# Adapter chain, 8 batches: steps four to six in another order, one layer-1 weight loaded in 32-row blocks

## The edit

The lists of every compute engine are written anew for steps four to six, and the loop starts at t = 6. Layer 1's weight of batch 6 comes in blocks, as those of batches 1, 2, 3, 5 and 7 do. The row units of batch 4 use three banks in place of one. Layer 0 of batch 4 uses ps_wt[1]. The last sweep of layer 2 waits for its weight's rest in two halves. Within a step, the turning and rounding of layer 1's weight moves from step t-1 to step t. The helper `turned` follows `ROWS`, so `load_w1`, `w1_turn`, `w1_round` and `w1_rest` act for batch 6, and its `row_*` calls do nothing.

```diff
         def layer0_bank(b):
-            return flat(ps_wt[1]) if b in (2, 3) else ps_20[:]
+            return flat(ps_wt[1]) if b in (2, 3, 4) else ps_20[:]
...
-        ROWS = (0, 4, 6)
+        ROWS = (0, 4)
...
-        def row_bank():
-            return ps_wt[1][:]
+
+        ROW_BANKS = {4: (0, 2, 1, 2)}
+
+        def row_bank(b, k):
+            return ps_wt[ROW_BANKS[b][k]][:]
...
             b_rest(3)
             w1_rest(2, 0)
             w1_rest(2, 1)
+            b_rest(4)
             w2_rest(2, 0)
             w2_rest(2, 1)
             w1_rest(3, 0)
-            for t in range(4, NB):
+            w1_rest(3, 1)
+            b_rest(5)
+            w2_rest(3, 0)
+            w2_rest(3, 1)
+            for t in range(6, NB):
+                w2_rest(t - 2, 0)
+                w2_rest(t - 2, 1)
+                w1_rest(t - 1, 0)
                 w1_rest(t - 1, 1)
                 b_rest(t)
-                w2_rest(t - 1, 0)
-                w2_rest(t - 1, 1)
-                w1_rest(t, 0)
+            w2_rest(LAST - 1, 0)
+            w2_rest(LAST - 1, 1)
+            w1_rest(LAST, 0)
             w1_rest(LAST, 1)
             w2_rest(LAST, 0)
 
...
                     before(act, m3_ok, C * b + c - 1)
+                    if c < 2 and b + 1 in ROW_BANKS:
+
+                        parts = [k for k in range(C) if ROW_BANKS[b + 1][k] == 2 * c]
+                        act.wait_ge(row_lo, C * (rows1(b + 1) - 1) + parts[-1] + 1)
                     nc.scalar.activation(sign_bank(c), mask_raw[b % 3][:, c], ACT.Identity,
                                          scale=coeff_two[:, b:b + 1], bias=coeff_neg[:, b:b + 1]).then_inc(cs_ok, 1)
...
             x1_out(2)
+            x_round(0, 3)
+            signs(0, [3])
+            a_round(3)
             x_round(2, 1)
-            signs(0, [3])
             b_round(3)
-            x_round(0, 3)
-            a_round(3)
+            x_round(1, 2)
             w1_round(2, 0)
-            x_round(1, 2)
             w1_round(2, 1)
             h_round(3)
             x3_copy(1)
             signs(1, range(C))
+            b_round(4)
+            x1_out(3)
+            x_round(0, 4)
+            x_round(2, 2)
+            a_round(4)
             w2_round(2, 0)
-            x1_out(3)
             w2_round(2, 1)
-            x_round(2, 2)
+            x_round(1, 3)
             w1_round(3, 0)
+            signs(2, [0])
             w1_round(3, 1)
-            for t in range(4, NB):
+            signs(2, [1])
+            h_round(4)
+            x3_copy(2)
+            signs(2, [2, 3])
+            b_round(5)
+            x_round(0, 5)
+            x1_out(4)
+            a_round(5)
+            x_round(2, 3)
+            w2_round(3, 0)
+            row_round(4, 0)
+            row_round(4, 1)
+            w2_round(3, 1)
+            row_round(4, 2)
+            x_round(1, 4)
+            row_round(4, 3)
+            signs(3, range(C))
+            h_round(5)
+            x3_copy(3)
+            w2_round(4, 0)
+            x1_out(5)
+            x_round(2, 4)
+            w2_round(4, 1)
+            for t in range(6, NB):
                 x_round(0, t)
                 a_round(t)
                 row_round(t - 1, 3)
-                signs(t - 2, [0])
+                w1_round(t - 1, 0)
                 x_round(1, t - 1)
+                w1_round(t - 1, 1)
                 b_round(t)
-                signs(t - 2, range(1, C))
-                w2_round(t - 1, 0)
-                w2_round(t - 1, 1)
+                signs(t - 2, range(C))
                 row_round(t, 0)
                 h_round(t)
-                w1_round(t, 0)
                 x3_copy(t - 2)
-                w1_round(t, 1)
                 row_round(t, 1)
+                w2_round(t - 1, 0)
                 x1_out(t)
                 x_round(2, t - 1)
                 row_round(t, 2)
-            signs(LAST - 1, [0, 1])
+                w2_round(t - 1, 1)
+            w1_round(LAST, 0)
+            w1_round(LAST, 1)
             x_round(1, LAST)
-            signs(LAST - 1, [2, 3])
+            signs(LAST - 1, range(C))
+            x3_copy(LAST - 1)
             w2_round(LAST, 0)
             w2_round(LAST, 1)
-            x3_copy(LAST - 1)
-            signs(LAST, [0, 1])
             x_round(2, LAST)
-            signs(LAST, [2, 3])
+            signs(LAST, range(C))
             x3_copy(LAST)
...
+            a_rest(3)
             x_rest(2, 1)
-            m3_add(0, [3])
-            x_rest(0, 3)
-            a_rest(3)
             w1_turn(2, half[0])
+            x_rest(1, 2)
             w1_turn(2, half[1])
+            x3_out(1)
             dve.wait_ge(bias3_ld, 16)
             y_out(0)
-            x_rest(1, 2)
-            x3_out(1)
             h_rest(3)
-            m3_add(1, [0, 1])
+            b_turn(4)
+            m3_add(1, range(C))
+            x2_out(2)
             w2_turn(2, half[0])
-            m3_add(1, [2])
-            x2_out(2)
+            x_rest(0, 4)
+            x_rest(2, 2)
             w2_turn(2, half[1])
-            m3_add(1, [3])
+            a_rest(4)
+            y_out(1)
+            x_rest(1, 3)
             w1_turn(3, half[0])
             w1_turn(3, half[1])
-            for t in range(4, NB):
+            x3_out(2)
+            m3_add(2, [0, 1])
+            h_rest(4)
+            b_turn(5)
+            m3_add(2, [2, 3])
+            x2_out(3)
+            w2_turn(3, half[0])
+            x_rest(0, 5)
+            x_rest(2, 3)
+            a_rest(5)
+            w2_turn(3, half[1])
+            row_rest(4, 0)
+            row_rest(4, 1)
+            y_out(2)
+            row_rest(4, 2)
+            x_rest(1, 4)
+            row_rest(4, 3)
+            m3_add(3, [0])
+            x3_out(3)
+            m3_add(3, [1, 2, 3])
+            x2_out(4)
+            b_turn(6)
+            h_rest(5)
+            w2_turn(4, half[0])
+            w2_turn(4, half[1])
+            for t in range(6, NB):
                 x_rest(2, t - 2)
                 row_rest(t - 1, 2)
                 x_rest(0, t)
                 a_rest(t)
                 row_rest(t - 1, 3)
-                b_turn(t)
-                m3_add(t - 2, [0])
+                w1_turn(t - 1, half[0])
+                w1_turn(t - 1, half[1])
                 x_rest(1, t - 1)
                 y_out(t - 3)
-                m3_add(t - 2, [1])
-                w2_turn(t - 1, half[0])
-                m3_add(t - 2, [2])
+                if t > 6:
+                    b_turn(t)
+                m3_add(t - 2, [0])
                 x3_out(t - 2)
-                w2_turn(t - 1, half[1])
-                m3_add(t - 2, [3])
+                m3_add(t - 2, [1, 2, 3])
                 x2_out(t - 1)
-                w1_turn(t, half[0])
                 row_rest(t, 0)
                 h_rest(t)
-                w1_turn(t, half[1])
                 row_rest(t, 1)
+                w2_turn(t - 1, half[0])
+                w2_turn(t - 1, half[1])
             x_rest(2, LAST - 1)
...
-                    n = C * (rows1(b) - 1) + k
                     pe.wait_ge(w1_rows_ld[k], 16 * rows1(b))
-                    before(pe, row_lo, n)
+                    bank = ROW_BANKS[b][k]
+                    if bank in ROW_BANKS[b][:k]:
+
+                        pe.wait_ge(row_lo, C * (rows1(b) - 1) + ROW_BANKS[b].index(bank) + 1)
+                    elif bank == 1:
+
+                        pe.wait_ge(x_ok[1], 5)
+                    else:
+
+                        pe.wait_ge(m3_ok, C * (b - 2) + (C - 1 if bank == 0 else C))
                     for c in range(C):
                         part = as_loaded(w1_raw[b % 2])[:, k, c * P:(c + 1) * P]
-                        last = nc.tensor.transpose(row_bank()[:, c, :], part, ident[:])
+                        last = nc.tensor.transpose(row_bank(b, k)[:, c, :], part, ident[:])
                     last.then_inc(row_tp, 1)
...
                 pe.wait_ge(x_lo_ok[0], b + 1)
-                if b == 3:
+                if b in (3, 4):
                     pe.wait_ge(x_ok[1], b)
-                elif b > 3:
+                elif b > 4:
                     pe.wait_ge(x_ok[3], b - 1)
...
-                pe.wait_ge(*((unit_lo, W2 + C) if b == 0 else (w2_lo_ok, 2 * b)))
-                sweep(layer2_bank(b), x_hi[2], w2_lo, closes=True).then_inc(mm[2], 1)
+                for h, (a, e) in enumerate(halves):
+
+                    pe.wait_ge(*((unit_lo, W2 + C) if b == 0 else (w2_lo_ok, 2 * b if b == LAST else 2 * b - 1 + h)))
+                    last = sweep(layer2_bank(b), x_hi[2], w2_lo, range(a, e), closes=True)
+                last.then_inc(mm[2], 1)
...
-            layer1(1)
-            x3_turn(0)
+            layer1(1, lambda: x3_turn(0))
             a_turn(3)
+            x0_turn(3)
             x2_turn(1)
             layer3(0)
             x1_turn(2)
-            x0_turn(3)
             layer2(1)
             layer0(3, lambda: x3_turn(1))
             layer1(2)
             x0_turn(4)
```

(114 more changed lines are left out.)

## The computation

```python
A, Bw = lora_A_w[ids0], lora_B_w[ids0]                       # rank 16
x = x + (einsum('bsd,od->bso', x, base_weight) + base_bias
         + einsum('bsr,bor->bso', einsum('bsd,brd->bsr', x, A), Bw))
x = x + einsum('bsi,boi->bso', x, weight1[ids1])             # 512 x 512 of each batch
x = x + einsum('bij,bkj->bik', x, weight2[ids2])             # 512 x 512 of each batch
x = x + einsum('bsi,oi->bso', x, W) + b + einsum('bsi,bio->bso', x, 2*mask - 1) * coeff
```

## Baseline

| | |
|---|---|
| time, median of 3 runs | 158.02 us (157.5 to 158.62) |
| the profiled execution | 158.24 us |
| its span | 156.1 us |
| TensorE matmuls (PE) | 139.2 us busy, 89% |
| TensorE weight loads (PEld) | 103.5 us, 66% |
| VectorE (DVE) | 105.2 us, 67% |
| ScalarE (ACT) | 96.8 us, 62% |
| GpSimd (POOL) | 71.9 us, 46% |
| DMA | 32.94 MB, mean 211 GB/s |

### One profiled run, no edit

How to read it: one execution, slowest core, us unless ns; L and a number is a source line. 1 busy time by engine, 2 the same in 40 slices (tenths; PEclk the granted TensorE clock), 3 DMA queues, 4 the chain that set the end, 5 groups by cost and what they waited for, 6 DMA issues and landing times.

```text
span 156.1 us, 2440 instructions
## 1 busy us (share of the span) xinstructions
PE 139.2 (89%) x700; PEld 103.5 (66%) x700; DVE 105.2 (67%) x175; ACT 96.8 (62%) x149; POOL 71.9 (46%) x46
## 2 busy tenths in 40 slices
PE   6789999999798897886979999999879999998893
PEld 6568877887466772664965877488655875674571
DVE  0378718966829598749464796779464894988721
ACT  4486809687936778944563957595573849657310
POOL 1322211798733839945600469745600489505000
PEclk9999999999999999998799999999999999999999
DMA  5789999999999999999999999999999850010011
GB/s 153 251 275 363 226 231 307 209 289 210 214 315 198 197 210 308 198 265 358 246 206 206 313 251 210 375 274 213 217 333 205 212 191 2 0 67 0 0 71 68
DMA packets 37447, 32.94 MB, mean 211 GB/s; under 512 B 2552, under 2 KB 28152, under 8 KB 37434
## 3 DMA queue, kind: packets, MB, share of 16 engines
q1 hardware_dynamic: 36528, 31.86, 86.3%
q10 hardware_dynamic: 826, 0.66, 1.8%
q0 software_dynamic: 80, 0.26, 0.8%
HBM read 30.68 MB, written 2.10 MB: 210 GB/s over the span
## 4 chain that ended last, share of the span: by engine, by line
SPq 32%; PE 26%; DVE 15%; issue 12%; DMA 7%; ACT 6%; ACTq 0%; DVEq 0%
SPq L269 13%; PE ps L912 10%; DMA w_own<-in_L_cond_weight_dram 6%; SPq L295 5%; DVE w_t L608 5%; SPq L248 3%; DVE m L657 3%; SPq L231 3%; PE ps_xt L796 3%; SPq L240 2%; SPq L257 2%; ACT b_stack L454 2%; PE ps L841 2%; PE ps L834 2%; PE ps L836 2%
## 5 line engine op out<-in xcount | busy, mean ns | idle before, releaser
L361 POOL TENSOR_TENSOR w_lo<-w_t,w_hi 128x1024 fp32r<-128x1024 f32 x23 | 54.5, 2385 | 24.2 <-ACT w_hi L430 24.2
L430 ACT ACTIVATE w_hi<-w_t 128x1024 fp32r<-128x1024 f32 x24 | 25.2, 1058 | 15.9 <-DVE w_t L608 14.3
L599 DVE TENSOR_TENSOR x_lo<-ps_xt,x_hi 128x512 fp32r<-128x512 f32 x24 | 16.4, 685 | 22.8 <-ACT x_hi L419 22.7
L373 POOL TENSOR_TENSOR b_stack<-b_t,b_stack 32x512 fp32r<-32x512 f32 x8 | 12.5, 1566 | 40.6 <-ACT b_stack L454 40.6
L912 PE MATMUL ps<-m,x_t 128*128 128x512 f32 x56 | 26.0, 598 | 0.9 <-ACT x_t L424 0.9
L471 ACT ACTIVATE ps_wt<-m,coeff_neg,coeff_two 128x512 f32<-128x512 int32 x32 | 24.2, 775 | 3.4 <-DVE m L657 2.7
L657 DVE TENSOR_TENSOR m<-ps_wt,w_t 128x512 f32<-128x512 f32 x32 | 21.1, 668 | 4.6 <-ACT ps_wt L471 4.5
L796 PE MATMUL ps_xt<-ident,x_n 128*128 128x128 f32 x128 | 20.0, 281 | 3.6 <-DVE x_lo L599 1.1
L608 DVE STREAM_TRANSPOSE w_t<-w_own 128x512 f32<-128x512 f32 x32 | 20.5, 682 | 2.6 <-DMA w_own<-in_L_cond_weight_dram 2.6
L796 PEld LDWEIGHTS ps_xt<-ident,x_n 128*128 128x128 f32 x128 | 15.3, 145 | 10.0 <-issue 5.6
L419 ACT ACTIVATE x_hi<-ps_xt 128x512 fp32r<-128x512 f32 x24 | 14.2, 595 | 11.3 <-PE ps_xt L796 11.3
(11 more groups left out here) (97 smaller groups left out, 234.7 us busy)
## 6 DMA issues: line engine op xcount, KB each, us to landing
w_own<-in_L_cond_weight_dram SPq DMA_DIRECT2D x40, 256.0 KB, 7.7
m<-in_mask_Bx4096x_ik_dram SPq DMA_DIRECT2D x32, 256.0 KB, 6.1
base_raw<-in_L_cond_weight_dram SPq DMA_DIRECT2D x16, 256.0 KB, 7.7
w_own<-in_L_cond_weight_dram SPq DMA_DIRECT2D x4, 512.0 KB, 6.0
x_n<-in_x_dram SPq DMA_DIRECT2D x7, 256.0 KB, 6.7
out_dram<-y_n SPq DMA_DIRECT2D x7, 256.0 KB, 6.9
base_raw<-_L_cond_base_weight_dram SPq DMA_DIRECT2D x4, 256.0 KB, 4.4
w_raw<-in_L_cond_W_dram SPq DMA_DIRECT2D x4, 256.0 KB, 8.6
```

The source lines that it names most:

```text
L361: nc.gpsimd.tensor_tensor(lo[:, a:e], t_[:, a:e], hi[:, a:e].bitcast(F32), ALU.subtract).then_inc(lo_ok, 1)
L430: nc.scalar.activation(dst[:, a:e], src[:, a:e], ACT.Copy).then_inc(ok, 1)
L599: nc.vector.tensor_tensor(xl(l, b)[:], xt_bank(l)[:], xh(l, b)[:].bitcast(F32), ALU.subtract).then_inc(x_lo_ok[l], 1)
```

## Timing with the edit

Run time went down by 3.1%.

The kernel takes 154.19 us (median of 5 launches, 152.76 to 156.72) where the kernel before took 158.62 us beside it. The ratio is 0.969, with a 95% interval of 0.963 to 0.976, so 3.1% less. The profiled execution took 155.12 us with a span of 153.0 us (before 158.24 and 156.1).

What follows compares the result with a forecast made beforehand. TensorE was taken to bound the kernel where the change acts. From 158.0 us, 3 us for the sixth step and 2 us for steps four and five gave 153; the prediction was 153.5 us, range 151 to 157.5.

Steps and rivals of the forecast that it cites:

- TensorE is the bound, with one long wait for a transfer near 70 us: Around steps four and six: TensorE's matmuls busy 7.61 to 9.93 of 10 us; a layer-2 weight's wait ends near 69.6 us.
- Steps four and five give 2 us: Same work, smaller gaps: layer 0's 1.6 us wait and much of the wait around 70 us go; estimated 2 us.
- The sixth step gives 3 us, all on the path, and GpSimd stays out of it: Sixteen transposes (2.45 us) and about half of 3.0 us idle go; GpSimd's 9.5 us stays below a 15.6 us step.
- The strongest way to the other side: Steps five to seven: TensorE waits some 2 us each for GpSimd's four serial pieces, 160 us; slower by over 1%: 0.09.
- The slower transfer of batch 6's blocks counts nothing, since the weight is used later: Batch 6's weight comes in 512-byte pieces while transfers are near full, but is used later; counted as nothing.

## Looking back

### Why the prediction was right in sum and wrong in its parts

The forecast was 153.5 us, faster, and the kernel takes 154.2 us, 3.1% less than before. The main cause is the new order of steps four and five. Between the start of layer 3 of batch 1 and that of batch 3 the same work took 39.7 us before and 32.6 us after; every kernel with the new lists there took 32.6 to 33.9 us, also the one with batch 6 still in rows, and every one with the old lists 39.7 to 41.0. About 4 us of this lead are given back later.

- *TensorE is the bound, with one long wait for a transfer near 70 us.* That held. In the two steps TensorE idled 5.4 us before and 0.6 us after, which is 4.8 of the 7.15 us. Its busy time fell by 2.4 us, and the clock has a part in that: for 3 us after its idle time near 70 us it had run at the lower of its levels, 1.2 in place of 2.4 GHz (a granted clock of 0.50 from 73 to 76 us). The part is small. Two kernels with the old lists there (batch 6 in blocks and nothing else of the change, once with full masks and once with the masks of batches 3 to 7 loaded half wide, called half masks below) idled longer in step four and kept a granted clock of 1.00. TensorE was busy 1.3 and 1.4 us less than in the kernel before, and yet their two steps took 41.0 and 40.0 us. From the landing of the awaited weight to the next layer 3 both took 11.45 us, and the kernel before 12.05 us, so the clock is worth some 0.6 us of the 7, an estimate. What sets the length of step four in the old lists is the landing of that weight, 11.9, 13.8 and 12.8 us behind the start of the step in these three. In the new order VectorE turns the same weight from 73.46 us on, behind x_n and without a wait (the old list stood still until it landed at 69.6 us), and layer 0 of batch 4 no longer waits for x_n behind it. That is read from the lists; no run takes the order and the new bank of layer 0 apart.

- *Steps four and five give 2 us.* This term was mis-sized: they give 7.1 us. The gaps and the clock were all named, and then set at 2 us in sum because new orders leave gaps of their own. This one left almost none there.

- *The sixth step gives 3 us, all on the path, and GpSimd stays out of it.* This step failed. The sixth step gave 1.2 us. With blocks and the old lists it gave 2.8 us (18.6 to 15.8), so the price of the sixteen transposes was right; the new lists took 1.5 us of it. They turn, round and take apart layer 1's weight in the step that uses it, and GpSimd does it last, 2.38 us a piece. Comparing GpSimd's 9.5 us with a step of 15.6 us was the wrong test: it sat idle for 9.5 us, until ScalarE gave it its first piece, and then ran up to TensorE's need.

- *The strongest way to the other side: four serial pieces hold up layer 1 in steps five to seven.* It came true in kind, in steps six and seven, and TensorE's waits for GpSimd sum to 4.0 us. With those pieces of half width the sixth step, the seventh and the tail were 1.6, 0.5 and 1.2 us shorter and the time fell to 152.2 us. So it is a cost of about 3 us inside a kernel that is still faster. That GpSimd is slow at this is in line with the Trainium skill (GPSIMD Engine Reference, Elementwise — side-by-side cycle accounting), which has GpSimd about twice as slow as VectorE in an elementwise addition of fp32. Here the same subtraction of 128 x 1024 took 2.39 us on GpSimd and 1.22 us on VectorE, which takes a half of the last layer-2 weight.

- *The slower transfer of batch 6's blocks counts nothing, since the weight is used later.* This held for the change: with half masks, 2.6 MB less to load, the kernel was about 1 us below itself, and its late steps stayed within 0.1 us. It does not hold for the blocks alone. There the sixth step gave 2.8 us and the tail took 1.0 us back, in which the last layer-2 weight landed late; with half masks the tail was as short as before. The times of its launches, 156.5 to 157.8 us, show no gain over the kernel before (156.6 us at its fastest), since the wait near 70 us was longer in that trace, before the edit acts. The new order alone, with batch 6 in rows, was slower than the kernel before, 160.8 us and more: the lead of 7 us ran into rows that had not landed, and the sixth step took 23.4 us. So the order pays only with the blocks, which put the next weight's use a step later. The forecast summed the two as if they were independent, and never asked how far ahead of its landing a weight would be wanted once there was a lead.

- *The seventh step and the tail were not in the sum.* The seventh step took 1.7 us more and the tail grew from 25.4 to 28.7 us. It is the new lists there that cost this. With half masks and the old lists of ScalarE, VectorE and GpSimd from step six on, the seventh step took 14.9 us and the tail 25.4 us; with half masks and the new lists 16.4 and 28.7 us. In the tail 1.2 us are GpSimd's pieces, by the run that halved them. The other 2 us stand beside new waits of TensorE for x_n, x_hi and x_lo (1.5, 1.3 and 1.1 us); which lines of the lists make them stays open. Yet the old lists are no remedy by themselves. The new order up to step five with the old lists from step six, expected at 148.5 us, took 154.7 us at best: its sixth step took 23.5 us, with VectorE waiting for weights in the middle of its list, against 17.3 us with the new lists. With half masks the sixth step still took 22.6 us; how much of this is transfers alone stays open.

So the total was right by luck, because two errors cancelled: the forecast had 5.1 us too little in steps four and five, and 6.7 us too much from there on (1.8 in the sixth step, 1.7 in the seventh, 3.3 in the tail).

### What to carry to other kernels

In a software pipeline with in-order queues, cut both traces at the same matmul of each step and compare the lengths; a net of 3 us was 8.4 won and 5.3 lost. Check too whether a stretch that differs lies behind the first place where the edit acts: step four differed by 1.3 us ahead of any changed transfer. Before counting a gain early in the kernel, look up for each later use of a transfer how long before it the data landed, since a lead beyond that becomes a wait, and the transpose that waits holds up all that stands behind it. Compare a helper engine not with the length of the step but with the time between its first input and the use of its last output.

### What the runs showed of the hardware

- The same bytes move more slowly in 512-byte pieces. In the kernel before 202 GB/s went through at a DMA share of 1.19 from 78 to 81 us, where nearly only such blocks were under way, and 376 GB/s at a share of 1.03 from 69 to 71 us, where it was mostly rows of 2 KB.
- The time that SyncE's queue held packets (share times span) is no stable measure of that. With batch 6 in blocks, 1,536 packets more and the same 31.86 MB, it rose from 134.7 to 145.0 us in the old lists, but only from 138.0 to 138.9 and 140.4 us in the new ones. With half masks, so fewer bytes in as many packets, it fell from 145.0 to 133.3 us and from 142.3 to 135.1 us in the kernels with old lists from step six on, and from 140.4 to 139.6 us in the kernel after.
- The same subtraction on VectorE, 128 x 1024, took 1.97 or 1.98 us in the five kernels with the old end and 1.22 us in the five with the new one. In the old end it starts while GpSimd's own piece runs (140.18 to 142.55 us), in the new one GpSimd has been done for 2 us. GpSimd's piece took 2.36 or 2.37 us in both. So only VectorE's piece was longer, by 0.75 us with 0.9 us of overlap. That the overlap is the cause is not shown, as no run changed it alone. The two instructions in the timelines of the kernel before and the kernel after:

```profile
140.18 2.37 POOL L361 TENSOR_TENSOR w_lo<-w_t,w_hi 128x1024 fp32r<-128x1024 f32 x1 [5.27 <-ACT w_hi L430]
...
141.66 1.97 DVE L628 TENSOR_TENSOR w_lo<-w_t,w_hi 128x1024 fp32r<-128x1024 f32 x1
```

```profile
135.96 2.36 POOL L364 TENSOR_TENSOR w_lo<-w_t,w_hi 128x1024 fp32r<-128x1024 f32 x1 [1.47 <-ACT w_hi L441]
...
140.46 1.22 DVE L670 TENSOR_TENSOR w_lo<-w_t,w_hi 128x1024 fp32r<-128x1024 f32 x1
```

- The kernel before took 156.6 to 164.7 us over the 19 launches of this study, the kernel after 152.8 to 156.7 us over 9. The kernel before uses a weight as it lands, and in the three traces with the old lists near 70 us it landed 11.9 to 13.8 us behind the start of step four; that this makes the wider spread is not shown.
